# Split pairs of a two-layer expert kernel: two of three products joined into one of 512 columns

## The diff under test

In a split pair the product of the high weights takes the low and the high values as one moving operand of 512 columns (a view with two rows of 256, in one tensor that now holds both) and writes both halves of the bank; low weights by high values go to the second half, as do all products that aren't split. In the first split pair of a unit, the first chunk keeps two products of 256 unless it is the unit's chunk 0. ScalarE copies the first half out of the bank, and VectorE adds the second half to the copy (units 1, 2 and 3). The pairs computed by features in the last unit go up to pair 65 (63 to 65 were by tokens). There are 16 value buffers for 15, 9 rounded ones for 10, 7 warm-up products ahead of the first load for 8; the split pairs are others (21 as before), 6 of them have their low part from GpSimd (4 before), and all orders are new.

```diff
@@ -39,12 +39,12 @@
 STEPS = UNITS * PAIRS
 PIECES = [(0, 2), (2, 6), (6, 14), (14, 24), (24, 34)]
 
-NH, NR, NHI = 3, 15, 10
+NH, NR, NHI = 3, 16, 9
 
 WHOLE_UP = 12
-WARM_UP, WARM_MORE = 8, 2
-
-BY_TOKENS = 63
+WARM_UP, WARM_MORE = 7, 2
+
+BY_TOKENS = 66
 
 
 def each(text):
@@ -56,45 +56,48 @@
     return tuple(steps)
 
 
-SPLIT = each("17 28 40 42 44 46-51 53-62")
-LOW_POOL = each("17 28 40 42")
+SPLIT = each("17 27 40 44-51 54-55 57-61 63-65")
+LOW_POOL = each("17 27 40 44 48 51")
 
...
-    89: "atT:1", 90: "y:1", 96: "xT:3", 97: "router:3", 109: "ccT:3", 115: "out:2", 133: "join:0",
+    89: "atT:1", 90: "y:1", 95: "xT:3", 96: "router:3", 111: "ccT:3", 135: "out:2 join:0",
...
-    79: "xo:2", 82: "xo:3",
+    46: "split:3", 49: "route:3.0 route:3.1", 50: "route:3.2", 53: "route:3.3 route:3.4", 54: "route:3.5 acc:2",
+    80: "acc:3 xo:2 xo:3",
...
 LOW_DVE = tuple(n for n in SPLIT if n not in LOW_POOL)
+SPLIT_UNITS = (1, 2, 3)
+FIRST_SPLIT = tuple(min(n for n in SPLIT if n // PAIRS == q) for q in range(UNITS) if any(n // PAIRS == q for n in SPLIT))
 WEIGHED = tuple(n for n in range(STEPS) if n % PAIRS or n == 0)
 
 
@@ -277,9 +280,9 @@
         cc = sb("cc", [P, BS, E, ROWS])
         acc = sb("acc", [P, CB, T])
         place = nc.sbuf_base
-        r = sb("r", [P, NR, PAIR, T])
-        r_lo = nc.alloc_sbuf_tensor_at("r_lo", [P, NR, PAIR, T], F32R, offset=place)
-        r_hi = sb("r_hi", [P, NHI, PAIR, T], F32R)
+        r = sb("r", [P, NR + NHI, PAIR, T])
+        parts = nc.alloc_sbuf_tensor_at("parts", [P, NR + NHI, PAIR, T], F32R, offset=place)
+        r_lo, r_hi = parts[:, 0:NR], parts[:, NR:NR + NHI]
 
 
         th = sb("th", [P, 5])
@@ -314,7 +317,7 @@
 
         S = {n: sem(f"f_{n}") for n in
              ["xn", "xTp", "xTf", "xT_hi", "xsplit", "logits", "sig", "spread", "sharedT", "shared",
-              "comb", "ccT", "root", "acc", "outT", "xo",
+              "comb", "ccT", "root", "acc", "acc_half", "outT", "xo",
               "up", "relu", "squared", "weighted", "high", "low", "low_pool", "down", "half"]}
 
 
@@ -326,7 +329,7 @@
 
 
         H = [banks[:, i].rearrange("p (k t) -> p k t", k=PAIR) for i in range(NH)]
-        ACC = banks[:, 3, 0:T]
+        ACC_LOW, ACC = banks[:, 3, 0:T], banks[:, 3, T:2 * T]
         SIDE = [banks[:, 4 + i] for i in range(4)]
         SUMS = [SIDE[3][:, 0:P], SIDE[1][:, 0:P]]
 
@@ -479,7 +482,7 @@
             else:
                 wait_values(pe, n)
             if p == 0 and q > 0:
-                pe.wait_ge(S["acc"], q)
+                wait_acc(pe, q - 1)
             if n == BY_TOKENS:
                 pe.wait_ge(A["at"], CB)
                 pe.wait_ge(S["sig"], UNITS)
@@ -500,8 +503,13 @@
                     if n in SPLIT[:PAIRS] and (k == 0 or c in starts):
                         pe.wait_ge(down_lo_ready, sum(a <= c for a in starts))
                     high, low = r_hi[:, SPLIT.index(n) % NHI, k], r_lo[:, n % NR, k]
-                    nc.tensor.matmul(ACC, down_hi[:, c], high, start=c == 0, stop=False)
-                    nc.tensor.matmul(ACC, down_hi[:, c], low, start=False, stop=False)
+                    if c == 0 or n not in FIRST_SPLIT or k:
+                        apart = (NR + SPLIT.index(n) % NHI - n % NR) * PAIR * T
+                        low_high = bass.AP(low.tensor, low.offset, [low.ap[0], [apart, 2], [1, T]])
+                        nc.tensor.matmul(banks[:, 3], down_hi[:, c], low_high, start=c == 0, stop=False)
+                    else:
+                        nc.tensor.matmul(ACC, down_hi[:, c], high, start=False, stop=False)
+                        nc.tensor.matmul(ACC_LOW, down_hi[:, c], low, start=False, stop=False)
                     i = nc.tensor.matmul(ACC, down_lo[:, c], high, start=False, stop=c == PAIR * last - 1)
                     continue
                 if n < BY_TOKENS:
@@ -513,7 +521,7 @@
             i.then_inc(S["down"], 1)
 
         def pe_join(pe):
-            pe.wait_ge(S["acc"], UNITS)
+            wait_acc(pe, UNITS - 1)
             for s in range(BS):
                 nc.tensor.matmul(SUMS[s], acc[:, (UNITS - 1) % CB, s * P:(s + 1) * P], ident, start=False, stop=False)
 
@@ -691,10 +699,22 @@
             act.wait_ge(S["down"], BY_TOKENS if q == UNITS - 1 else (q + 1) * PAIRS)
             if q >= CB:
                 act.wait_ge(S["outT"], q - CB + 1)
-            nc.scalar.activation(acc[:, q % CB], ACC, ACT.Copy).then_inc(S["acc"], 1)
+            half = ACC_LOW if q in SPLIT_UNITS else ACC
+            nc.scalar.activation(acc[:, q % CB], half, ACT.Copy).then_inc(S["acc_half"], 1)
+
+        def dve_acc(dve, q):
+            dve.wait_ge(S["acc_half"], q + 1)
+            dve.wait_ge(S["down"], BY_TOKENS if q == UNITS - 1 else (q + 1) * PAIRS)
+            nc.vector.tensor_tensor(acc[:, q % CB], ACC, acc[:, q % CB], ALU.add).then_inc(S["acc"], 1)
+
+        def wait_acc(pe, q):
+            if q in SPLIT_UNITS:
+                pe.wait_ge(S["acc"], SPLIT_UNITS.index(q) + 1)
+            else:
+                pe.wait_ge(S["acc_half"], q + 1)
 
         def pe_transpose_out(pe, q):
-            pe.wait_ge(S["acc"], q + 1)
+            wait_acc(pe, q)
             if q == 1:
                 pe.wait_ge(S["root"], CB)
                 pe.wait_ge(A["rmat"], 1)
@@ -1122,6 +1142,8 @@
                         dve_down_low(dve, w)
                     if name == "route":
                         dve_route(dve, own, w, k)
+                    if name == "acc":
+                        dve_acc(dve, w)
                     if name == "xo":
                         dve_residual(dve, w)
                     if name == "anorm":
```

More of the change, by code:

```diff
@@ L56, in each @@
     return tuple(steps)
-SPLIT = each("17 28 40 42 44 46-51 53-62")
-LOW_POOL = each("17 28 40 42")
+SPLIT = each("17 27 40 44-51 54-55 57-61 63-65")
+LOW_POOL = each("17 27 40 44 48 51")
 PE_MAIN = (
-    "uuuuuuuuuuuduuddudduduudddddduddddduuuuuduuduuduuuuddudduddduddddddduuuuuuuuduuudududuuduudddddd"
-    "duuuuuduuuuuudddduuddduuddddduuddddddddd"
+    "uuuuuuuuuuuududdduududduudddddddddduuuuuduuuuuuudduuuddudddddddddddduuuuuuuuududdduuuuuuuddddddd"
+    "duuuuuududduudduuuuuudduuddddddddddddddd"
 )
 PE_SIDE = {
[4 rows of a table removed]
[4 rows of a table added]
 }
 ACT_MAIN = (
-    "rsrrssrrrsrsrsrrrrssrsssssrrrsrsssrsrhrrsrssrrsssrrrrrrrssssssshrrrsssrrrsrrrsssrrssrrssssrrssrr"
-    "hrrhsshrssshhhrrhhrrsrrrsrssssrrhhrsrhhshsshhshsrrrhhhsssrrss"
+    "rrssrrrsrssrrrssrssrsrrrrrssssrrsssshrrrsrsrrrrrrrrssssssssrrrshssssrsrsrrrrrrssssssrrrssrssrrrh"
+    "ssrrrhhsssshhhrrsrrshrsrrhsshrrsrsrrrssssrhhhhhhhsrssshrhhsrs"
 )
 ACT_SIDE = {
[5 rows of a table removed]
[6 rows of a table added]
 }
-DVE_MAIN = "wwwwwwwwwwwwwwwwwwwwwwwwwwwwwwwwwwwwwwwwwwwwlwwwwwlllllwwwwlwlwllwlwllwwwllllwwwww"
+DVE_MAIN = "wwwwwwwwwwwwwwwwwwwwwwwwwwwwwwwwwwwwwwwwwwwwwlwwwlllwlwwwwwwwwwwlllllllwwwwlllww"
 DVE_SIDE = {
[9 rows of a table removed]
[9 rows of a table added]
 }
 LOW_DVE = tuple(n for n in SPLIT if n not in LOW_POOL)
+SPLIT_UNITS = (1, 2, 3)
+FIRST_SPLIT = tuple(min(n for n in SPLIT if n // PAIRS == q) for q in range(UNITS) if any(n // PAIRS == q for n in SPLIT))
 WEIGHED = tuple(n for n in range(STEPS) if n % PAIRS or n == 0)
```

## The program it belongs to

```python
def body(acc, ew):                       # 64 experts, all of them computed for all tokens
    wu, wd, c = ew                       # [128, 64], [64, 128], combine weight by token (0 if not chosen)
    return (acc + c[:, None] * (relu2(xf @ wu) @ wd), None)
routed, _ = jax.lax.scan(body, jnp.zeros_like(xf), (up_w, down_w, combine.T))
shared = relu2(xf @ shared_up_w) @ shared_down_w
...
x = x + 0.5 * ffn(layernorm(x))          # before the attention and again behind it
```

## Where the time went without the edit

| | |
|---|---|
| time, median of 3 runs | 135.5 us (135.1 to 135.65) |
| the profiled execution | 134.99 us, span of its slowest core 133.2 us |
| TensorE busy | 128.9 us (97%) |
| VectorE busy | 117.6 us (88%) |
| ScalarE busy | 106.2 us (80%) |
| GpSimd busy | 12.2 us (9%) |
| chain that ended last | PE 69%, DVE 22%, issue 5%, ACT 2% |
| between 115 and 125 us | TensorE, VectorE and ScalarE busy for 10.0 us each |

### Its profile

The page is one execution under the profiler, slowest core; times in us unless marked ns, Lnnn a source line. Parts: engine busy times, 40 slices in busy tenths (PEclk is TensorE's granted clock), DMA queues, the critical chain, the costliest instruction groups (busy, mean ns, idle before and its releaser), DMA issues.

```text
span 133.2 us, 3340 instructions; the slowest of 8 cores (132.6 to 133.2 us)
## 1 busy us (share of the span) xinstructions
PE 128.9 (97%) x1206; PEld 120.4 (90%) x1206; DVE 117.6 (88%) x409; ACT 106.2 (80%) x210; POOL 12.2 (9%) x37
## 2 busy tenths in 40 slices
PE   6999999999999999999999999989999999999992
PEld 6988889999899999879988999979999999999992
DVE  0589989999998999999999889999999999999941
ACT  4169999999999998486832999937969999999910
POOL 1007700002103000002000000003300000000000
PEclk9999999999999999999999999999999999999999
DMA  3999980000000000000000000000000000000011
GB/s 111 208 269 315 358 302 38 0 2 0 0 0 5 2 0 5 0 5 0 0 0 0 5 2 0 0 5 5 2 0 5 2 0 0 5 0 0 0 39 39
DMA packets 2463, 5.77 MB, mean 43 GB/s; under 512 B 272, under 2 KB 1296, under 8 KB 2448
## 3 DMA queue, kind: packets, MB, share of 16 engines
q1 hardware_dynamic: 2304, 5.37, 13.4%
q10 hardware_dynamic: 144, 0.20, 0.4%
HBM read 5.31 MB, written 0.26 MB: 42 GB/s over the span
## 4 chain that ended last, share of the span: by engine, by line
PE 69%; DVE 22%; issue 5%; ACT 2%; DVEq 0%
PE banks L508 18%; PE banks L414 8%; PE banks L418 6%; PE banks L420 6%; PE banks L419 6%; DVE r L444 5%; PE banks L505 4%; PE banks L504 4%; PE banks L503 4%; PE banks L1158 3%; PE banks L511 3%; DVE later_q L853 2%; PE banks L909 1%; DVE up_raw L835 1%; ACT r L432 1%
## 5 line engine op out<-in xcount | busy, mean ns | idle before, releaser
L427 ACT ACTIVATE r<-banks 128x512 f32<-128x512 f32 x68 | 38.8, 600 | 6.1 <-PE banks L420 4.1
L444 DVE TENSOR_TENSOR r<-r,root 128x512 f32<-128x512 f32 x64 | 41.5, 693 | 0.7 <-ACT root L686 0.5
L508 PE MATMUL banks<-r,down_raw 128*128 128x256 f32 x168 | 40.9, 382 | 0.0
L432 ACT ACTIVATE r<-r 128x512 f32<-128x512 f32 x68 | 39.4, 632 | 0.0
L418 PE MATMUL banks<-xT_hi,up_hi 128*128 128x256 f32 x112 | 35.5, 317 | 0.0
L508 PEld LDWEIGHTS banks<-r,down_raw 128*128 128x128 f32 x168 | 30.1, 190 | 3.5 <-DVE r L444 0.2
L419 PE MATMUL banks<-xT_lo,up_hi 128*128 128x256 f32 x112 | 31.6, 282 | 0.0
L420 PE MATMUL banks<-xT_hi,up_lo 128*128 128x256 f32 x112 | 31.6, 282 | 0.0
L418 PEld LDWEIGHTS banks<-xT_hi,up_hi 128*128 128x128 f32 x112 | 21.3, 190 | 1.0 <-DVE xT_lo L582 0.4
L419 PEld LDWEIGHTS banks<-xT_lo,up_hi 128*128 128x128 f32 x112 | 21.3, 190 | 0.4
L420 PEld LDWEIGHTS banks<-xT_hi,up_lo 128*128 128x128 f32 x112 | 21.3, 190 | 0.0
(11 more groups left out here) (167 smaller groups left out, 167.2 us busy)
## 6 DMA issues: line engine op xcount, KB each, us to landing
up_raw<-up_w SPq DMA_DIRECT2D x2, 640.0 KB, 9.9
down_raw<-down_w SPq DMA_DIRECT2D x2, 640.0 KB, 13.7
up_raw<-up_w SPq DMA_DIRECT2D x1, 512.0 KB, 6.5
down_raw<-down_w SPq DMA_DIRECT2D x1, 512.0 KB, 11.9
attn_b<-attn_in SPq DMA_DIRECT2D x1, 294.0 KB, 14.5
up_raw<-up_w SPq DMA_DIRECT2D x1, 256.0 KB, 4.1
down_raw<-down_w SPq DMA_DIRECT2D x1, 256.0 KB, 10.9
later_b<-later_in SPq DMA_DIRECT2D x1, 216.5 KB, 7.5
```

Source lines behind the costliest of these rows:

```text
L427: nc.scalar.activation(r[:, n % NR], H[n % NH], ACT.Relu).then_inc(S["relu"], 1)
L432: nc.scalar.activation(r[:, n % NR], r[:, n % NR], ACT.Square, scale=0.5 if p == 0 and q else 1.0)\
L444: nc.vector.tensor_tensor(r[:, n % NR], r[:, n % NR], weights, ALU.mult).then_inc(S["weighted"], 1)
L508: i = nc.tensor.matmul(ACC, down_raw[:, c], r[:, n % NR, k], start=c == 0, stop=c == PAIR * last - 1)
```

## Forecast, written ahead of the run

TensorE was taken to set the pace (69% of the span), VectorE and ScalarE nearly full. Terms -0.85 - 0.1 - 0.2 + 0.3 = -0.85 us, counted as -0.75 us for waits, gave 134.75 us, range 133.8 to 135.8.

## On the chip

About level: a run takes 0.46% more time than it did.

| | before | changed |
|---|---|---|
| executions | 22 | 22 |
| median | 135.38 us | 135.73 us |
| all but the latest six of the changed | 135.1 to 135.65 us | 135.39 to 135.9 us (16, median 135.69) |
| the latest six | | 136.78, 137.16, 137.19, 137.33, 137.58, 153.58 us |
| ratio | | 1.0046, 95% interval 1.0031 to 1.006 |

The kernel became slower by 0.46%. Two things lie in this: the usual execution takes 0.3 us longer, and five of 21 take a further 1.1 to 1.9 us. The profile of before was taken in one of its quicker executions (134.99 us); so of the 0.8 us between the two spans only some 0.3 us is typical.

The account below looks back on a forecast made before the run.

Parts of the forecast that it names:

- The product: Split pairs: one 512-column product replaces two of 256 in 41 chunks, saving about 0.02 us each, some 0.85 us in all.
- three by-token pairs: Three pairs go from by-token (0.89 us) to by-feature (0.86 us), saving 0.1 us in all.
- warm-up: Before the first load: one warm-up product dropped, 0.24 us for each of its two instructions, 0.2 us credited.
- the end: Kernel's end: 0.2 us charged for the join's wait on copy and addition, 0.1 us for the first result's store.
- waits: VectorE and ScalarE nearly full in the same stretches: part of the 0.85 us gain becomes waits, leaving 0.75 us.
- My strongest way to a slower end: 512-column product takes the full 0.237 us; new order and added step before the join make TensorE wait: near 136.4 us.
- VectorE's sum level: VectorE adds the bank's halves three times, near 0.4 us each, but hands two subtractions to GpSimd: sum stays level.
- the join: At the end: waits for ScalarE's 0.42 us copy, then the addition; about 1.1 us of products between; charged 0.2 us.
- the late store: At the end: the first result's store now starts close to the last ones; charged 0.1 us.

## Review

### Why the prediction was wrong

I forecast 134.75 us, 0.75 us faster than 135.5; measured were 135.73 us against 135.38, with usual executions 0.31 us above the kernel before (135.69 us). The time lies just inside my range (133.8 to 135.8), but that is luck: the direction was wrong, and so were two of the terms behind it.

The main cause: joining the products gives TensorE only 0.25 us, and the addition that it needs has to be paid for, by waiting or by a rearrangement. Four versions show it, each as its difference from the kernel before in its own batch:

| | without the addition | with the addition |
|---|---|---|
| the joined product in the old orders | -0.25 us | +0.53 us |
| the joined product and the whole rearrangement | +0.31 us | +0.31 us |

The rearrangement (orders, choice of split pairs, buffers, by-token pairs, warm-up) hides the addition, which costs 0.78 us in the old orders, but itself costs 0.56 us: -0.25 + 0.56 = +0.31 us, the measured slowdown.

Two steps of the prediction failed, and the sign needed both. The product was credited with 0.85 us and brought 0.25: 0.60 us off. Everything else together was put at +0.1 us (three by-token pairs -0.1, warm-up -0.2, the end +0.3, waits +0.1) and cost 0.56: 0.46 us off. With either one as forecast the kernel would still have come out faster by these figures (-0.29 or -0.15 us). My strongest way to a slower end named just this, a long product at full price and waits from the new order and the added step; its mechanism came, and its time (136.4 us) lay 0.7 us above the usual execution.

**The product: the mechanism was there, its price was wrong.** The prediction let a rounded product of 512 columns cost 0.215 us, the step of a float32 instruction of 256 columns. In the changed kernel the long product steps by 0.230 us against 0.237 us for two short ones, so 7 ns a chunk and not 20. With it alone in the kernel before, and no addition of the halves, the gain was 0.25 us (134.87 against 135.12). The Trainium skill (TensorE: Matmul & The Clock Gate, "Back-to-back issue gap") gives N/2.4 ns plus about 2.5 ns as the gap of an isolated product at full clock, which is 216 ns at 512 columns and 109 ns at 256. This trace's rounded products, in a stream with a weight load for each, differ: 230 and 118 ns; here the measurement decides. The float32 instruction had the other price, so its row did not stand for this one. The two rounded prices make 0.44 ns a column and 6 ns that do not depend on the columns, and that fixed part is nearly all that joining saves.

**The rearrangement: counted as nearly free, and it cost 0.56 us.** The prediction allowed 0.1 us for all waits that new orders may bring, without working them out. The trace shows TensorE losing 0.64 us before the router of unit 1 and 0.61 us before the combine weights of unit 3, where it lost nothing before, and 0.85 us more in the opening (0.43 us of it the dropped warm-up product's time), and winning back some 0.7 us around the attention. Both waits are also there without the addition. Moving these two entries later did not help: the next up product then waited 0.63 us for VectorE's low part of the weights. Which part of the rearrangement costs the 0.56 us was not isolated.

**The addition on VectorE: its work was seen, its place was not.** I held VectorE's sum level, and it is (117.6 and 118.2 us busy), and I charged the addition only at the end of the kernel. But in the old orders the three additions cost 0.78 us (135.91 with them against 134.87 without, each against its own before); the trace shows 0.42 us of this where unit 2's transposes wait for copy and addition in a row, some 20 us before the end. In the new orders it does not show: 0.31 us above before with and without.

**The warm-up product: a gain was credited, a risk came.** I credited 0.2 us of what I read as 0.24 us for each of its two instructions; they step by 0.213 us. With 8 again the changed kernel took 135.79 us, 0.1 us more than its usual 135.69, which six executions do not tell from nothing or from 0.2. But with 7, executions came late in each of the four kernels that had it at full clock, 15 of 44; in the kernels with 8, none of 71. Five of them are in the measured result. One late execution was traced: a core whose first real product could start only at 5.28 us stood idle for 1.08 us, ran on at half pace to 10.2 us and ended 1.4 us behind the next slowest core. The steps of 0.43 us for 0.216 us are what the lower of TensorE's two clocks (1.2 for 2.4 GHz) would give; the profile's granted clock reads 1.00 there, so it shows only in the steps. The Trainium skill (TensorE: Matmul & The Clock Gate, "What's actually happening") says that the clock follows how busy the array has been and that the number of slow products at a start varies from run to run. The traces agree: behind gaps of 0.66 to 1.08 us the half pace lasted until 8.7 to 10.7 us on three cores, and on five others behind 0.53 to 0.79 us it was over by 7.2 us. Shown are the gap and the half pace behind it, in old and new orders; that the one dropped product makes all of the 15 is argued from the counts. In the old orders, at a granted clock of about 0.83, none of 14 executions was late with 7, five of 12 with 6 and two of 23 with 8, so there the rate is not confirmed.

**What held.** Three pairs moved from tokens to features gave the small gain foreseen, 0.1 us of steps. The end was charged 0.3 us and cost 0.1 us: the join lost 0.09 us and the late store nothing.

### What to carry to other kernels

Price a longer instruction from a row of its own kind. Joining two products saved little more than their fixed part, here 7 ns of 237 a chunk and 0.25 us in all; a step that it adds between engines has to be hidden for less than that, and here neither waiting for it (0.78 us) nor hiding it (0.56 us) was. Where three engines are nearly full at once, a wait on the busiest one may only mark where another is late: here moving the entry moved the wait. Filler work ahead of a first load is better sized for its latest arrival, as what is saved in the usual execution (0.1 us or nothing here) stands against some 1.5 us in the late ones. Look at all executions, not at the median alone.

### What was not expected of the hardware

- A rounded product steps by 118 ns at 256 columns and 230 ns at 512, 0.44 ns a column, whereas a float32 product's instruction of 256 columns steps by 216 ns.
- The first rounded product behind a float32 one shows a step of 0.31 us for 0.12, but the float32 instruction ahead of it one of only 0.03 us for 0.216: the pair costs what the two cost alone, so such gaps in single rows are not losses.
- Behind a gap of 0.66, 0.73 and 1.08 us ahead of the first real product TensorE kept its half pace until 10.7, 8.7 and 10.2 us; on five other cores, with gaps of 0.53 to 0.79 us, it was at full pace by 7.2 us. The length of the gap alone does not decide it.
